# A Mamba and mixture-of-experts pair of layers: the last layer in the order of token halves instead of expert groups

**Trace summary.** The page is one execution under the profiler, slowest core; times in us unless marked ns, Lnnn a source line. Parts: engine busy times, 40 slices in busy tenths (PEclk is TensorE's granted clock), DMA queues, the critical chain, the costliest instruction groups (busy, mean ns, idle before and its releaser), DMA issues.

```text
span 707.9 us, 9334 instructions
## 1 busy us (share of the span) xinstructions
PE 559.6 (79%) x2291; PEld 366.2 (52%) x2293; DVE 504.9 (71%) x640; ACT 276.6 (39%) x479; POOL 350.0 (49%) x206
## 2 busy tenths in 40 slices
PE   3536765564729989999999999995065999999996
PEld 1212222222514556666666666663063688888885
DVE  3998899998673368888888888226769466666665
ACT  2475333330113665555555555332120133333331
POOL 0158666663177307888898888671423012222220
PEclk8667999998659999999999999998556699999999
DMA  9999222210023386679766684454101001111001
GB/s 289 341 280 348 77 71 70 73 59 1 8 104 120 104 258 199 236 237 284 227 213 215 214 298 148 119 149 149 52 0 45 1 23 45 45 45 44 22 0 59
DMA packets 56015, 93.32 MB, mean 132 GB/s; under 512 B 6816, under 2 KB 34544, under 8 KB 55992
## 3 DMA queue, kind: packets, MB, share of 16 engines
q1 hardware_dynamic: 24216, 45.23, 19.5%
q10 hardware_dynamic: 28512, 39.20, 17.8%
q0 software_dynamic: 3264, 8.61, 3.9%
HBM read 68.69 MB, written 24.33 MB: 131 GB/s over the span
## 4 chain that ended last, share of the span: by engine, by line
PE 62%; DVE 24%; issue 4%; POOL 4%; DMA 3%; ACT 2%; SPq 1%; ACTq 1%; DVEq 0%; POOLq 0%
PE ps L472 20%; PE ps L568 19%; PE ps L506 11%; DVE hs L1196 8%; DVE ps L1192 4%; PE ps L497 3%; PE ps L487 2%; PE ps L384 1%; DVE u L1099 1%; POOL xd L1033 1%; PE ps L432 1%; PE ps L445 1%; PE ps L585 1%; POOL delta L1063 1%; DVE stats L1219 1%
## 5 line engine op out<-in xcount | busy, mean ns | idle before, releaser
L995 POOL TENSOR_TENSOR hC<-hs,Csb 128x1024 f32<-128x1024 f32 x64 | 151.9, 2374 | 90.1 <-DVE hs L1196 85.8
L472 PE MATMUL ps<-ug,xdT 128*128 x376 | 160.4, 550 | 3.1 <-ACT xdT L820 1.3
L1196 DVE TENSOR_TENSOR_SCAN hs<-dA,ps 128x1024 f32<-128x1024 f32 x64 | 146.3, 2286 | 4.7 <-DVE ps L1192 1.5
L735 ACT ACTIVATE dA<-delta,negA 128x510 f32<-128x510 f32 x128 | 84.7, 711 | 64.6 <-DVE hs L1196 58.6
L384 PE MATMUL ps<-hC,ident 128*128 128x512 f32 x128 | 68.0, 657 | 48.1 <-POOL hC L995 48.1
L1078 POOL TENSOR_TENSOR w_lo<-g1w,w_hi 128x768 fp32r<-128x768 f32 x16 | 29.7, 1858 | 128.1 <-ACT w_hi L926 128.1
L472 PEld LDWEIGHTS ps<-ug,xdT 128*128 128x128 f32 x376 | 67.5, 193 | 46.8 <-issue 45.2
L506 PE MATMUL ps<-dn,hT 112*128 x376 | 89.5, 381 | 2.2 <-ACT xdT L820 1.2
L1381 DVE SCALAR_TENSOR_TENSOR pg<-th,ps 128x448 f32<-128x448 f32 x47 | 29.1, 619 | 85.2 <-ACT th L812 84.9
L1052 POOL TENSOR_TENSOR y<-y,hC 128x1024 f32<-128x1024 f32 x32 | 75.4, 2356 | 2.5
L506 PEld LDWEIGHTS ps<-dn,hT 112*128 112x128 f32 x376 | 67.6, 190 | 10.8 <-issue 3.3
(11 more groups left out here) (204 smaller groups left out, 935.5 us busy)
## 6 DMA issues: line engine op xcount, KB each, us to landing
ug<-in_up0T SPq DMA_DIRECT2D x16, 896.0 KB, 5.0
Bsb<-bcd ACTq DMA_DIRECT2D x35, 256.0 KB, 4.1
Csb<-bcd ACTq DMA_DIRECT2D x34, 256.0 KB, 3.9
Csb<-c0d ACTq DMA_DIRECT2D x32, 256.0 KB, 3.2
dn<-in_down0T SPq DMA_DIRECT2D x16, 448.0 KB, 6.8
xd<-ysb SPq DMA_DIRECT2D x1, 6400.0 KB, 21.5
xd_sb<-xd ACTq DMA_DIRECT2D x50, 128.0 KB, 3.6
g1w<-in_grp SPq DMA_DIRECT2D x16, 384.0 KB, 3.1
```

The costliest lines, as they stand in the source:

```text
L472: ins = pe.matmul(ps[:, 2 + part, 0:H0], xdT[:, c % 2, kc, :], ug_flat[:, bass.ds(w * (KC * 2 * H0) + (kc * 2 + part) * H0, H0)], start=(k ...
L735: ins = act.activation(dA[:, q, d, :].rearrange("p (b l) -> p b l", b=2)[:, :, 1:L], delta[:, d, h * HALF:(h + 1) * HALF].rearrange("p (b ...
L995: return pool.tensor_tensor(hC[:, q, :, :], hs[:, q, :, :], Csb[:, c, :].unsqueeze(1).to_broadcast([P, ND, HALF]), ALU.mult)
L1196: return dve.tensor_tensor_scan(hs[:, q, :, :].rearrange("p a b -> p (a b)"), dA[:, q, :, :].rearrange("p a b -> p (a b)"), driven.rearran ...
```

**Timings so far.**

| | before |
|---|---|
| time, median of 3 | 710.16 us |
| profiled execution | 709.73 us |
| its span | 707.9 us |
| TensorE busy, of the span | 559.6 us (79%) |
| VectorE | 504.9 us (71%) |
| ScalarE | 276.6 us (39%) |
| GpSimd | 350.0 us (49%) |
| mean granted TensorE clock | 0.902 |

**Task.**

```python
x = x + mixer0(ctx, layernorm(x))
x = x + moe0(layernorm(x))
x = x + mixer1(ctx, layernorm(x))        # ... * silu(z), z = layernorm(x)
xn = layernorm(x)
su = xn @ w_shared_up                    # 64 + 64 columns
shared = silu(su[:, 64:]) * su[:, :64] @ w_shared_down
scores = sigmoid(xn @ w_gate)            # 64 experts
w = scores of the top 6, divided by their sum
pos = number of earlier tokens that took the same expert
valid = pos < 128
for each expert e:                       # w_up 256 x 64, w_down 32 x 256
    y_e = silu(xn @ up_e[:, :32]) * (xn @ up_e[:, 32:]) @ w_down_e
out = x + shared + sum of w * valid * y_e
```

**Change tried.** The loop over groups is turned inside out: half-groups 0 to 15 are the 16 groups for tokens 0 to 511, 16 to 31 the same groups for tokens 512 to 1023. The weights of every group are now loaded and split twice, in rings of 3 slots for the load, the high and the low part (before 4, 2 and 2). Ahead of the first half-group only the first half's normalization, logits, choice, ranking and weights are made; the second half's, and the shared expert of both, stand between half-groups of the first half and early ones of the second, at fixed numbers (`beside`, `beside1`). The first half of the output is added and stored in the middle of the second half's groups. The loops are written out, where before they were hardware loops. The diff, cut:

```diff
-        GR = 4
+        GR = 3
         GN = grp1.shape[2]
+        HG = 2 * NG
+        sh_t, sh_p, sh_h = hC[:, 0, 0, :], hC[:, 0, 1, :], hC[:, 1, 0, :]
...
-        w_hi, w_lo = sb("w_hi", [P, RING, GN], F32R), sb("w_lo", [P, RING, GN], F32R)
+        w_hi, w_lo = sb("w_hi", [P, GR, GN], F32R), sb("w_lo", [P, GR, GN], F32R)
...
-            for q in range(GR):
-                sp.dma_start(g1w[:, q, :], grp1[q]).then_inc(s_g1[q], 16)
-            with sp.Fori(1, NG // GR) as i:
-                for q in range(GR):
-                    sp.wait_ge(g_wlo, i * GR + q - GR + 1)
-                    sp.dma_start(g1w[:, q, :], grp1[bass.ds(i * GR + q, 1), :, :].rearrange("o p n -> (o p) n")).then_inc(s_g1[q], 16)
-            for h in range(2):
+            def store(h):
                 tiles = slice(h * TT // 2, (h + 1) * TT // 2)
                 sp.wait_ge(dve_s.sem, DVE[f"out{h}"])
                 sp.dma_start(out_t[:, tiles, :], xs[:, tiles, :]).then_inc(s_store, 16)
+            for n in range(HG):
+                if n >= GR:
+                    sp.wait_ge(g_wlo, n - GR + 1)
+                sp.dma_start(g1w[:, n % GR, :], grp1[n % NG]).then_inc(s_g1[n % GR], 16)
+                if n == NG + 8:
+                    store(0)
+            store(1)
             sp.wait_ge(s_store, 32)
...
-            def up1(q, h, n):
-                if n is not None:
-                    pe.wait_ge(g_p, n)
-                for part, done in ((0, g_g), (1, g_v)):
-                    if part == 1 and n is not None:
-                        pe.wait_ge(g_q, n)
+            def up1(n):
+                h, q = n // NG, n % GR
+                pe.wait_ge(g_wlo, n + 1)
+                if n % NG == 0:
+                    pe.wait_ge(pool_s.sem, POOL[f"xlo1_{h}"])
+                for part, done, read in ((0, g_g, g_p), (1, g_v, g_q)):
+                    if n:
+                        pe.wait_ge(read, n)
                     ins = parts(ps[:, 4 + part, :], w_hi, w_lo, x_hi, x_lo,
-                                [((slice(None), q % RING, slice((2 * c + part) * P, (2 * c + part + 1) * P)),
+                                [((slice(None), q, slice((2 * c + part) * P, (2 * c + part + 1) * P)),
                                   (slice(None), c, slice(h * HALF, (h + 1) * HALF))) for c in range(KC)], True)
                     ins.then_inc(done, 1)
-                if n is not None:
+            def weight_row(n):
+                h, q = n // NG, n % GR
+                if n:
                     pe.wait_ge(g_h, n)
-                pe.matmul(ps[:, 6, :], selr[:, q % RING, :], w_of[:, h * HALF:(h + 1) * HALF],
+                if n % NG == 0:
+                    pe.wait_ge(dve_s.sem, DVE[f"wlo1_{h}"])
+                pe.matmul(ps[:, 6, :], selr[:, q, :], w_of[:, h * HALF:(h + 1) * HALF],
                           start=True, stop=True).then_inc(g_w, 1)
-            def down1(q, h, n):
-                pe.wait_ge(g_hlo, n)
+            def down1(n):
+                h, q = n // NG, n % GR
+                pe.wait_ge(g_hlo, n + 1)
                 for t in range(4):
                     j = 4 * h + t
                     ins = parts(ps[:, j // 2, (j % 2) * C:(j % 2 + 1) * C], h_hi, h_lo, w_hi, w_lo,
-                                [((slice(None), h, slice(t * P, (t + 1) * P)),
-                                  (slice(None), q % RING, slice(4 * P, 4 * P + C)))], False)
+                                [((slice(None), n % 2, slice(t * P, (t + 1) * P)),
+                                  (slice(None), q, slice(4 * P, 4 * P + C)))], n % NG == 0 and j % 2 == 0)
                 ins.then_inc(g_dn, 1)
-            def ffn1():
-                pe.wait_ge(pool_s.sem, POOL["xlo1_1"])
-                pe.wait_ge(dve_s.sem, DVE["wlo1_1"])
-                def group(i, q):
-                    pe.wait_ge(g_wlo, i * GR + q + 1)
-                    for h in range(2):
-                        n = (i * GR + q) * 2 + h
-                        up1(q, h, n + 1)
-                        if not isinstance(n, int) or n > 0:
-                            down1((q + h - 1) % GR, 1 - h, n)
-                for q in range(GR):
-                    group(0, q)
-                with pe.Fori(1, NG // GR) as i:
-                    for q in range(GR):
-                        group(i, q)
-                down1(GR - 1, 1, 2 * NG)
...
-            transpose_in(1)
-            logits(1, gate1, E1)
-            shared_up1()
-            earlier(1, E1)
-            shared_down1(0)
-            pe.wait_ge(dve_s.sem, DVE["route1"])
-            for h in range(2):
+            def turn_w1(h):
+                pe.wait_ge(dve_s.sem, DVE[f"route1_{h}"])
                 for j in range(4):
                     ins = pe.transpose(ps[:, 6 + h, j * P:(j + 1) * P],
                                        w2x[:, 4 * h + j, :, :].rearrange("p a e -> p (a e)"), ident[:, :])
                 mark(ins, f"wT1_{h}")
-            shared_down1(1)
+            def ffn1():
+                up1(0)
+                earlier1(0)
+                turn_w1(0)
+                weight_row(0)
+                beside = {5: (turn_xn, 1, 1), 6: (logits, 1, 1, gate1, E1, 7), 11: (earlier1, 1), 13: (turn_w1, 1),
+                          15: (shared_up1, 0), 17: (shared_down1, 0), 19: (shared_up1, 1), 22: (shared_down1, 1)}
+                for n in range(1, HG):
+                    up1(n)
+                    weight_row(n)
+                    down1(n - 1)
+                    if n in beside:
+                        beside[n][0](*beside[n][1:])
+                down1(HG - 1)
...
+            def earlier1(h):
+                pe.wait_ge(dve_s.sem, DVE[f"sel1_{h}"])
+                for j in range(4 * h, 4 * h + 4):
+                    ins = rank_of(E1, j, ps[:, 6 + h, (j % 4) * E1:(j % 4 + 1) * E1])
+                mark(ins, f"pos1_{h}")
...
+            turn_y(1, 0)
+            turn_xn(1, 0)
+            logits(1, 0, gate1, E1, 6)
+            turn_y(1, 1)
             ffn1()
...
+            def weights_hi(n):
+                q, g = n % GR, n % NG
+                act.wait_ge(s_g1[q], n // GR * 16 + 16)
+                if n >= GR:
+                    act.wait_ge(g_dn, n - GR + 1)
+                act.activation(selr[:, q, :], sel64[:, g * P:(g + 1) * P], ACT.Copy)
+                act.activation(w_hi[:, q, :], g1w[:, q, :], ACT.Copy).then_inc(g_whi, 1)
...
+            weights_hi(0)
+            weights_hi(1)
+            gate_tanh1(0)
+            take_xn(1, 0)
+            gate_tanh1(1)
+            split_x1(0)
+            scores1(0)
+            weights_hi(2)
+            beside1 = {5: [(take_xn, 1, 1)], 6: [(split_x1, 1), (scores1, 1)], 13: [(take_w1, 1)],
+                       15: [(shared_tanh1, 0)], 19: [(shared_tanh1, 1)]}
+            for n in range(HG):
+                gate1_tanh(n)
+                if n == 0:
+                    take_w1(0)
+                split_h1(n)
+                if n and n + 2 < HG:
+                    weights_hi(n + 2)
+                for f, *where in beside1.get(n, ()):
+                    f(*where)
...
+            low, high = slice(0, 4), slice(4, 8)
+            rstd_of("zstat1_0", low)
+            weights_lo(0)
+            rstd_of("nstat1_0", low)
+            rstd_of("zstat1_1", high)
+            rest_x1(0)
+            for n in range(1, HG):
+                weights_lo(n)
+                if n == 3:
+                    rstd_of("nstat1_1", high)
+                if n == 8:
+                    rest_x1(1)
...
+            last = TOPK0 - 1
+            for j in range(4):
+                combine(last, j)
+                if j:
+                    tile_stats(j - 1)
+            dve.wait_ge(s_comb, last * TT + 4)
+            norm_stats("zstat1_0", range(4), 3)
+            combine(last, 4)
+            combine(last, 5)
+            times_gate1(0)
+            combine(last, 6)
+            combine(last, 7)
+            tile_stats(4)
+            tile_stats(5)
+            add_y(1, 0)
+            add_stats(1, 0)
+            tile_stats(6)
+            dve.wait_ge(s_comb, last * TT + 8)
+            norm_stats("zstat1_1", range(4, 8), 3)
+            normalize(1, 0)
+            times_gate1(1)
...
+            def gated1(n):
+                dve.wait_ge(g_th, n + 1)
+                dve.scalar_tensor_tensor(pg[:, n % 2, :], th[:, n % 2, :], 1.0, ps[:, 4, :], ALU.add, ALU.mult).then_inc(g_p, 1)
+                dve.wait_ge(g_v, n + 1)
+                dve.wait_ge(g_p, n + 1)
+                dve.scalar_tensor_tensor(hx[:, n % 2, :], pg[:, n % 2, :], 0.5, ps[:, 5, :], ALU.mult, ALU.mult).then_inc(g_q, 1)
+            def weighted1(n):
+                dve.wait_ge(g_w, n + 1)
+                dve.wait_ge(g_q, n + 1)
+                dve.tensor_tensor(hT[:, n % 2, :], hx[:, n % 2, :], ps[:, 6, :], ALU.mult).then_inc(g_h, 1)
+                dve.wait_ge(g_hhi, n + 1)
```

(183 more changed lines are left out.)

186 lines of the change are left out of this document (64 added, 122 removed), and 4 rows, old and new, of the table DVE.

**Effect.** New time over old: 0.9958, so close to no change.

| | before | changed |
|---|---|---|
| median | 709.84 us (708.76 to 711.66, 6 runs) | 706.60 us (706.10 to 707.79, 6 runs) |
| ratio to before, 95% interval | | 0.9958 [0.9943, 0.9973] |
| span of the profiled execution | 707.9 us | 705.1 us |
| first weight row after the way in (half-group 1) | 565.96 us | 543.23 us |
| from there to the last weight row (half-group 31) | 132.34 us | 152.32 us |

What follows compares the result with a forecast made beforehand. The prediction took TensorE to bound the kernel where the change acts. From 710.2 us it took 24 for the shorter way in, added 10 of moved work and 4 of TensorE waits: 700 us, range 692 to 708.

Steps and rivals of the forecast that it cites:

- What bounds the stretch: Last layer's half-groups: TensorE sets the end, 4.18 us of matmuls plus 0.23 for the weight row, back to back, 32 times.
- The way in: From the last combining step to the first down projection: first down starts near 542 to 543, about 24 us earlier.
- Moved work: Inside the loop on TensorE: second half's logits 1.7 us, shared up 2.5, shared down 3.8, transposes and ranking 2.2; about 10.
- 4 us of TensorE waits: Inside the loop: VectorE's slack is 2 to 3 us per half-group, some routing pieces overrun it; 4 us charged.
- GpSimd's doubled work lengthens VectorE's pieces: In the loop: low weight parts made 32 times instead of 16; an operation like L1284's comparison took 1.80 us, 0.42 alone.
- The way to the other side: GpSimd blocks VectorE or weight chain lags 0.5 us per half-group; gain 14, loop gives back 30, near 726; slower 0.08.

**Why the prediction was wrong.**

The change gained 3.2 us, a ratio of 0.9958 [0.9943, 0.9973], where 10 us and 700 us were forecast; the direction was right, the size was not. **The main cause: with the first half alone ahead, the first weight row of the steady stretch came 22.7 us earlier (543.23 instead of 565.96 us), and the 30 half-groups behind it took 152.3 us instead of 132.3. Of these 20 us, 11.6 are the second half's and the shared expert's matmuls, for which TensorE has no gap, and 8.4 are waits for VectorE and GpSimd and what follows them, half clock above all.** With GpSimd's low weight part cut to a sixth, 4.5 of the 8.4 us went and the kernel took 702.0 us, a ratio of 0.9905.

- *What bounds the stretch, TensorE at 4.18 + 0.23 us per half-group.* Right, the same rows after.
- *The way in about 24 us shorter, first down near 542 to 543.* Right within about 1 us: 543.46 instead of 566.35, 22.9 us.
- *Moved work of about 10 us on TensorE.* Mis-sized, 11.6. The two shared ups, halved to 2.5 us from one row of 5.02, took 3.44: in that old row the granted clock was 0.50 up to 535 us and 0.98 from there, so it was not all half clock. The shared down took 4.2 instead of 3.8; logits, transposes and ranking came out as sized (4.0 instead of 3.9).
- *4 us of TensorE waits, since VectorE has 2 to 3 us of slack per half-group and only some pieces overrun it.* This is the step that failed; the loss was 8.4 us. The slack is there once, not in every half-group. A hidden block goes round pg, hx, hT, its high part, ScalarE's weight split and the next tanh in 4.38 us, and TensorE's round is 4.41, so a half-group without extra work heals 0.03 us. The proof is the part of the loop with the second half's scores and comparison, in which GpSimd stretched no VectorE operation. TensorE lost 2.2 us there; with the same pieces spread over more half-groups 2.4; with ScalarE's weight split moved out of the round into a wait 1.1; with both edits 0.6. In the whole kernel the pieces spread alone gave nothing (stretch 152.5 us), the moved split 150.8, both 147.7 and a ratio of 0.9906, but over the whole stretch the moved split also changes the collisions with GpSimd and the half clock. How the 8.4 us divide between collisions and the missing slack is therefore shown only roughly: without most of GpSimd's work 3.9 us stay.
- *GpSimd's doubled work lengthens VectorE's pieces.* The mechanism was right, and with the waits behind it about as large (4.5 us) as the whole charge: `w_lo` starts 1.7 us behind the end of hT, just where the pieces stand, and held VectorE for 1.6 us in the normalization, 1.5 in the choice of experts and 0.95 in their shares. When the high part alone was shortened, `w_lo` came 0.5 us earlier, met the first operation of every piece, and the kernel took 708.75 us (ratio 0.9995), so that the whole gain was gone.
- *Half clock inside the loop.* Not foreseen: behind the longest wait, 2.45 us, the granted clock was 0.50 for 2 us and the up matmuls took 4.53 us instead of 2.75.
- *The way to the other side.* The prediction named it, GpSimd blocking VectorE and the weight chain falling behind, but as a loss in all half-groups. It stayed in half-groups 4 to 11, beside the second half's normalization and routing; behind them TensorE waited for nobody up to the last half-group.

On which operations collide, the Trainium skill, page "SBUF — State Buffer", section "Who interferes with whom", says that VectorE and GpSimd share one pair of SBUF ports, that an operation holds it for its whole length, and that on VectorE's side this concerns two-port modes and operations with two SBUF inputs. The traces agree: pg, hx and hT, with an input in PSUM, took 0.69 us with `w_lo` beside them or not, and the reciprocal 1.75 both ways, while tensor_scalar, tensor_tensor and the scan waited for the end of `w_lo`.

What stays open: 3.6 to 3.9 us of loss in the best kernels. With the complete work, the pieces spread and the split moved, 3 of them are waits that stand behind two operations that GpSimd still stretched; a kernel in which `w_lo` avoids them was not tried.

**What to carry to other kernels.**

When work is put between the steps of a loop that one engine fills, count the slack of the others as a store, not as an income: the store refills per step only by the difference between the full engine's step and the longest round through the other engines, here 0.03 us. Look for what stands inside such a round without having to (a preparation for two steps later between a result and the next), and move it into a wait before spacing the work: here spacing gave nothing back until that was done. And an operation that another engine can hold up is dear by the moment it starts, not by its length: one of 0.17 us cost 1.63.

**What the runs showed of the hardware that was not expected.**

- A VectorE operation of 128x4 elements, 0.17 us alone, lasts 1.63 us if it starts 0.36 us after a GpSimd operation of 1.96 us; in each piece of the routing only one operation paid.
- The length of TensorE's pause does not by itself say whether the clock falls: behind a pause of 2.45 us (changed kernel) and one of 3.05 (split moved) the granted clock was 0.50, behind one of 3.08 (short high part) it stayed at 1.00.
- Code that is the same up to there reached the first addition of y between 511.54 and 515.26 us in the seven profiled executions with the new order. A single profile's end says less on a change of 3 us than its stretch does.
